# Criss-cross attention: a transposed half kept and turned on GpSimd, statistics moved into attention, column logits issued in the join, attention transfers of eight rows

**Trace summary.** The page is one execution under the profiler, slowest core; times in us unless marked ns, Lnnn a source line. Parts: engine busy times, 40 slices in busy tenths (PEclk is TensorE's granted clock), DMA queues, the critical chain, the costliest instruction groups (busy, mean ns, idle before and its releaser), DMA issues.

```text
span 4016.8 us, 80516 instructions
## 1 busy us (share of the span) xinstructions
PE 3198.6 (80%) x26268; PEld 2108.6 (52%) x26268; DVE 2124.6 (53%) x3288; ACT 1267.3 (32%) x3106; POOL 2144.7 (53%) x2004
## 2 busy tenths in 40 slices
PE   0899977677699996866669999576767999876766
PEld 0344446666544444756644444475654444466665
DVE  8667688222366668622246766852224555693222
ACT  0233336222133334722203333462221333363222
POOL 0789830444488981044458988014446898503444
PEclk9999988666699997976669999797667999977666
DMA  9677720999967771299987776149997555307999
GB/s 364 222 234 236 234 90 27 341 342 343 357 211 229 240 229 43 93 340 347 350 313 225 241 228 214 34 142 350 348 345 245 153 160 152 109 24 270 358 353 341
DMA packets 892069, 951.64 MB, mean 237 GB/s; under 512 B 45920, under 2 KB 571232, under 8 KB 891232
## 3 DMA queue, kind: packets, MB, share of 16 engines
q1 hardware_dynamic: 552944, 680.64, 51.7%
q10 hardware_dynamic: 338928, 268.76, 19.9%
HBM read 678.71 MB, written 270.53 MB: 236 GB/s over the span
## 4 chain that ended last, share of the span: by engine, by line
PE 53%; DMA 24%; DVE 10%; issue 6%; ACT 3%; POOL 2%; SPq 2%; DVEq 0%; ACTq 0%; POOLq 0%
PE banks L451 49%; DMA region_w<-v_scratch 13%; DMA region_w<-x_dram 6%; POOL region_c L430 2%; DMA feed_tiles<-v_scratch 2%; DVE region_b L896 2%; DVE region_c L904 2%; DMA region_a<-x_dram 2%; DVE region_c L926 2%; PE banks L476 1%; DVE region_b L998 1%; SPq L382 1%; ACT region_c L713 1%; SPq L385 1%; ACT region_c L727 1%
## 5 line engine op out<-in xcount | busy, mean ns | idle before, releaser
L451 PE MATMUL banks<-region_w,region_b 128*128 128x512 f16 x6144 | 1408.8, 380 | 8.9 <-issue 8.9
L430 POOL TENSOR_TENSOR region_c<-region_c,region_w 128x512 f32<-128x512 f32 x368 | 464.6, 1263 | 1431.2 <-ACT region_c L727 1147.3
L1011 DVE SCALAR_TENSOR_TENSOR region_c<-banks,region_c 128x512 f32<-128x512 f32 x512 | 354.1, 692 | 1180.8 <-PE banks L451 705.8
L451 PEld LDWEIGHTS banks<-region_w,region_b 128*128 128x128 f16 x6144 | 596.4, 98 | 722.4 <-issue 45.4
L451 PE MATMUL banks<-region_b,region_w 128*128 128x128 f16 (+1 forms) x6144 | 674.8, 271 | 128.3 <-DMA region_w<-v_scratch 57.9
L451 PE MATMUL banks<-region_a,region_w 128*128 128x128 f16 x4416 | 494.4, 294 | 280.4 <-DMA region_w<-v_scratch 279.8
L451 PEld LDWEIGHTS banks<-region_b,region_w 128*128 128x128 f16 x6144 | 445.2, 104 | 330.7 <-issue 132.1
L451 PEld LDWEIGHTS banks<-region_a,region_w 128*128 128x128 f16 x4416 | 404.1, 135 | 369.9 <-DMA region_w<-v_scratch 291.5
L409 POOL TENSOR_SCALAR region_b<-region_b,vectors 128x512 f32<-128x512 f32 x496 | 561.4, 1143 | 25.6 <-POOL region_b L404 25.6
L866 DVE SCALAR_TENSOR_TENSOR region_b<-banks,region_b 128x512 f16<-128x512 f32 x512 | 352.3, 688 | 408.6 <-ACT region_b L658 404.7
L658 ACT ACTIVATE region_b<-banks 128x512 f16<-128x512 f32 x512 | 306.9, 599 | 824.1 <-PE banks L451 824.1
(11 more groups left out here) (109 smaller groups left out, 3774.3 us busy)
## 6 DMA issues: line engine op xcount, KB each, us to landing
region_b<-x_dram SPq DMA_DIRECT2D x224, 1024.0 KB, 6.8
region_w<-v_scratch SPq DMA_DIRECT2D x752, 256.0 KB, 4.8
v_scratch<-region_b ACTq DMA_DIRECT2D x128, 1024.0 KB, 9.1
out_dram<-region_c ACTq DMA_DIRECT2D x512, 256.0 KB, 5.2
region_w<-x_dram SPq DMA_DIRECT2D x368, 256.0 KB, 5.3
feed_tiles<-v_scratch SPq DMA_DIRECT2D x272, 256.0 KB, 5.1
feed_tiles<-x_dram SPq DMA_DIRECT2D x144, 256.0 KB, 5.3
region_a<-x_dram SPq DMA_DIRECT2D x16, 2048.0 KB, 15.3
```

Source lines behind the costliest of these rows:

```text
L430: nc.gpsimd.tensor_tensor(part, part, x_feed[t], ALU.add).then_inc(x_added, 1)
L451: last = pe.matmul(dst, left[a](k), right[c](k), start=(at == 0), stop=(at == len(passes) - 1))
L1011: nc.vector.scalar_tensor_tensor(out=part, in0=bank4[:, s].rearrange("p (r n) -> p r n", r=R), scalar=ATT_DOWN, in1=part, op0=ALU.mult, op ...
```

**Starting point.**

- median of 3 runs: 4020.07 us (4019.47 to 4029.04)
- the profiled execution: 4018.6 us, span 4016.8 us
- busy: PE, DVE, POOL, ACT: 3198.6, 2124.6, 2144.7, 1267.3 us
- mean DMA rate over the span: 237 GB/s, 951.64 MB moved

**Computes.**

```
x: (4, 512, 128, 128) float32
n = group_norm(x, 32 groups, eps 1e-5)          # no scale, no shift
q, k = Wq n + bq, Wk n + bk                     # 64 channels each
v = Wv n + bv                                   # 512 channels
e_row = einsum('bchw,bchi->bihw', q, k)
e_col = einsum('bchw,bcjw->bjhw', q, k), with -inf where j == h
a_row, a_col = softmax over the 256 entries of (e_row, e_col)
out = x + einsum('bihw,bchi->bchw', a_row, v) + einsum('bjhw,bcjw->bchw', a_col, v)
```

**Change tried.**

- The low half of k is turned once for each image, by GpSimd, into 16 tiles that are kept until the column logits are done: three in the work space, eight in the feed tiles (which grow), five in the weights' region. VectorE's `turn_k_low`, which did this twice for each image, is gone.
- Three units of column logits have their products issued before the join's results are there, and the masking term is one matmul for four columns.
- What is left of the next image's statistics after its sums, which stood in the column-score stage and the join, runs in the first attention chunk.
- 10 instead of 12 score groups take the path with the subtraction on VectorE.
- Attention loads and stores units of eight rows or columns through six feed tiles, instead of four through seven. A transfer is 512 KB instead of 256 KB; the feed holds 3 MB instead of 1.75 MB.

```diff
-    FEED = 7
+    FEED = 6
+    FR = 8
...
-        k_low_pairs = region_c[:, 0:H * W // 2].bitcast(I32).rearrange("p (h j) -> p h j", h=H)
+        k_low_pairs = c16[:, 0:H * W].rearrange("p (h j e) -> p h j e", h=H, e=2)
...
-        k_low_turned = [carve(UR * P // 2) for _ in range(AHEAD + 1)]
+        KEPT = 3
+        k_low_cols = [carve(UR * P // 2).bitcast(F16) for _ in range(KEPT)]
...
-        VT = R * 2 * P
-
-        IN_W = 5
-        assert IN_W * VT <= WLEN and IN_W + 2 == FEED and VT == 2 * PIX
+        VT = FR * 2 * P
+
+        IN_W = 2
+        assert IN_W * VT <= WLEN and IN_W + 4 == FEED
         feed = ([region_w[:, t * VT:(t + 1) * VT] for t in range(IN_W)] +
-                [feed_tiles[:, t * PIX:(t + 1) * PIX].bitcast(F16) for t in range(FEED - IN_W)])
-        v_feed = [t.rearrange("p (r t c) -> p r t c", r=R, t=2) for t in feed]
+                [feed_tiles[:, t * FR * W:(t + 1) * FR * W].bitcast(F16) for t in range(FEED - IN_W)])
+        TURN = UR * P
+        k_low_cols += [feed_tiles[:, j * TURN // 2:(j + 1) * TURN // 2].bitcast(F16) for j in range(4 * FR * W * 2 // TURN)]
+        k_low_cols += [region_w[:, j * TURN:(j + 1) * TURN] for j in range(WLEN // TURN)]
+        assert len(k_low_cols) == UNITS
...
-        SHIFTED = [u for u in range(NG) if u % 8 in (1, 3, 6)]
+        SHIFTED = [u for u in range(NG) if u % 16 in (1, 4, 7, 10, 13)]
...
-        MEANS_AT, MOMENTS_AT, SQUARES_AT, VARIANCES_AT = (NG // 8 * j for j in (1, 2, 4, 5))
...
+        NF = NG // PER
+        STORED = 16 * NF // S
...
+                sp.wait_ge(logit_done, (b * 2 + 1) * UNITS)
...
+                pool.wait_ge(qk_ready, (b + 1) * NG)
+                stand(pool, "pool")
+                for n in range(UNITS):
+                    if n == KEPT:
+                        pool.wait_ge(v_done, V_AHEAD + (b + 1) * NG * R)
+                        stand(pool, "pool")
+                    nc.gpsimd.tensor_copy(k_low_cols[n],
+                                          k_low_pairs[:, :, n * UR // 2:(n + 1) * UR // 2, :].rearrange("p h j e -> p j h e")
+                                          ).then_inc(k_low_ready, 1)
...
-                        t = wait_feed(pool, m, "x", 0, u)
+                        if u % PER == 0:
+                            t = wait_feed(pool, m, "x", 0, u // PER)
                         part = acc[:, u * R:(u + 1) * R, :].rearrange("p r w -> p (r w)")
-                        nc.gpsimd.tensor_tensor(part, part, x_feed[t], ALU.add).then_inc(x_added, 1)
+                        nc.gpsimd.tensor_tensor(part, part, x_feed[t][:, u % PER * PIX:(u % PER + 1) * PIX], ALU.add
+                                                ).then_inc(x_added, 1)
...
-                        pe.wait_ge(k_low_ready, b * 2 * UNITS + turn + 1)
+                        pe.wait_ge(k_low_ready, b * UNITS + turn + 1)
                     for r in range(R):
-                        q, kh, kl = column(u * R + r, turn)
+                        q, kh, kl = column(u * R + r)
...
-                    if more and u == MEANS_AT:
-                        group_means(b + 1)
-                    if more and u == SQUARES_AT:
-                        group_variances(b + 1)
...
+                def place(d, u, r):
+
+                    return unit_pair(d, u)[:, r // R, (r % R) * P:(r % R + 1) * P]
+
                 def scores(d, u, r):
-                    if d == 1 and r == 0:
-                        pe.wait_ge(k_low_ready, (b * 2 + 1) * UNITS + u + 1)
-                    q, kh, kl = column(u * UR + r, UNITS + u) if d == 1 else (t[:, u * UR + r, :] for t in by_row)
-                    dst = unit_pair(d, u)[:, r // R, (r % R) * P:(r % R + 1) * P]
-                    pe.matmul(dst, kh, q, start=True, stop=False)
+                    q, kh, kl = column(u * UR + r) if d == 1 else (t[:, u * UR + r, :] for t in by_row)
+                    dst = place(d, u, r)
+                    if d == 1 and r % R == 0:
+                        pe.matmul(unit_pair(d, u)[:, r // R, :], ident_b[:],
+                                  far_b[:].unsqueeze(1).broadcast_to([P, R, P]), start=True, stop=False)
+                    pe.matmul(dst, kh, q, start=(d == 0), stop=False)
                     pe.matmul(dst, kl, q, start=False, stop=False)
-                    if d == 1:
-                        pe.matmul(dst, ident_b[:], far_b[:], start=False, stop=False)
                     return dst
+
+                for u in range(PAIRS):
+                    for r in range(UR):
+                        scores(1, u, r)
...
-                        dst, row = scores(1, u, r), u * UR + r
+                        row = u * UR + r
                         for part in range(3):
-                            last = pe.matmul(dst, ident_b[:, row:row + 1].to_broadcast([P, P]),
-                                             neg_l3[1][:, part, :], start=False, stop=(part == 2))
+                            last = pe.matmul(place(1, u, r), ident_b[:, row:row + 1].to_broadcast([P, P]),
+                                             neg_l3[1][:, part, :], start=False,
+                                             stop=(part == 2 and r % R == R - 1))
...
-                            dst = scores(d, u, r)
+                            dst = place(d, u, r) if d == 1 and u < PAIRS else scores(d, u, r)
...
+                            if u % PER == 0:
+                                t = wait_feed(pe, b * KC + c, "v", d, u // PER)
...
+                            if stats and d == 1 and u == NG - 1:
+                                group_means(b + 1)
+                            if stats and d == 0 and u == NG // 4:
+                                group_variances(b + 1)
+
+                chunk(0, more)
+                with pe.Fori(1, KC) as c:
+                    chunk(c, False)
...
-                if more:
-                    stat_logs(b + 1)
-                    stat_roots(b + 1)
...
-                    for u in range(NG):
-                        s = u % S
-                        act.wait_ge(bank_free[s], b * BANK_ALL + BANK_PROJ + BANK_SCORE + (c * 2 + 1) * NT + u // S + 2)
-                        act.dma_start(out_chunk[b][c][:, u * R:(u + 1) * R, :], acc[:, u * R:(u + 1) * R, :]
-                                      ).then_inc(acc_out[s], 16)
+                    for f in range(NF):
+                        for u in range(f * PER, (f + 1) * PER):
+                            act.wait_ge(bank_free[u % S],
+                                        b * BANK_ALL + BANK_PROJ + BANK_SCORE + (c * 2 + 1) * NT + u // S + 2)
+                        act.dma_start(out_chunk[b][c][:, f * FR:(f + 1) * FR, :], acc[:, f * FR:(f + 1) * FR, :]
+                                      ).then_inc(acc_out[f % S], 16)
+                        if stats and f == 3 * NF // 4:
+                            stat_logs(b + 1)
+                            stat_roots(b + 1)
...
-                def turn_k_low(turn):
-
-                    n = turn % UNITS
-                    pairs = slice(n * UR // 2, (n + 1) * UR // 2)
-                    nc.vector.tensor_copy(
-                        k_low_turned[turn % (AHEAD + 1)].bitcast(I32).rearrange("p (j h) -> p j h", j=UR // 2),
-                        k_low_pairs[:, :, pairs].rearrange("p h j -> p j h")).then_inc(k_low_ready, 1)
...
-                        turn_k_low(ahead)
...
-                    if more and u == 1:
-                        stat_means(b + 1)
-                    if more and u == MOMENTS_AT:
-                        stat_moments(b + 1)
-                    if more and u == VARIANCES_AT:
-                        stat_variances(b + 1)
...
-                for n in range(AHEAD + 1):
-                    turn_k_low(UNITS + n)
...
-                        if d == 1 and u > 0 and u + AHEAD < UNITS:
-                            turn_k_low(UNITS + u + AHEAD)
...
+                    if stats:
+                        stat_means(b + 1)
+                        stat_moments(b + 1)
...
+                        if stats and u == NG // 2:
+                            stat_variances(b + 1)
+                    if stats:
+                        stat_scales(b + 1)
```

More of the change, by code:

```diff
@@ L86, in criss_cross_program @@
         bv_s, norm_scale, norm_bias = (vectors[:, 3 + j * KC:3 + (j + 1) * KC] for j in range(3))
-        feed_tiles = sb("feed_tiles", [P, 2 * PIX], F32)
+        feed_tiles = sb("feed_tiles", [P, 4 * FR * W], F32)
         small = sb("small", [P, 12, KC], F32)
+        bn_sums = sb("bn_sums", [P, KC * NG * 6], F32)
         qk_rows = region_a[:].rearrange("p (h t w) -> p h t w", h=H, t=2)
@@ L130, in criss_cross_program @@
         qk_wide = carve(PIX)
-        bn = carve(KC * NG * 6).rearrange("p (k g s) -> p k g s", k=KC, g=NG)
+        bn = bn_sums[:].rearrange("p (k g s) -> p k g s", k=KC, g=NG)
         p_wide = [carve(UR * P) for _ in range(NS)]
-        k_low_turned = [carve(UR * P // 2) for _ in range(AHEAD + 1)]
+        KEPT = 3
```

(95 more changed lines are left out.)

**Outcome.** Change in run time: -4.0%.

The change takes the kernel from 4023.18 us to 3864.95 us (median of 4 runs, 3856.98 to 3869.01); the ratio is 0.9603, 95% interval 0.9582 to 0.9624 (the plain quotient of the two medians is 0.9607). The profiled execution took 3864.48 us, with a span of 3862.7 us.

A forecast was written before the change was run, and what follows sets the result against it. VectorE was taken to bound the column scores and logits, and transfers attention. About 25 us an image, 100 us in all, plus some 20 us in attention gave 3900 us, range 3840 to 3985, with 0.82 for faster.

The forecast's parts named there:

- the attention term: Attention, limited by transfers: a deeper feed against a longer tail gains 1 to 1.5 us for each of 16 chunks, some 20 us.
- A longer tail: End of an attention chunk: larger last stores lengthen the tail, set against a deeper feed that hides more of the dip.
- The term for scores and logits: Column scores and logits: work leaving VectorE saves about 30 us an image, about 25 stay after give-backs, 100 us in all.
- Column logits: Column logits: with VectorE's work gone they meet ScalarE and TensorE, so 3 us an image of the saving is given back.
- The turn on GpSimd: Column scores: a GpSimd copy of 1024 elements takes about 1.6 us, 16 take 25 us, hidden behind the scores.
- the slower case: GpSimd's copies take 5 us or more, column scores about 80 us, chunk ends 5 us more: about 4050 us, chance 0.12.

**Why the prediction was right in sum and wrong in its parts.**

The forecast was 3900 us, 3840 to 3985, and faster; 3865 us came. The likeliest time was off by 35 us of a gain of 158. Its two terms missed in opposite directions, 100 us forecast for scores and logits against 82 measured, and 20 us for attention against 72. That part of one error took off part of the other was luck.

**The main cause is the deeper feed of the attention stage.** Twelve feed tiles of 256 KB instead of seven, as the only change to the kernel before apart from the smaller scratch for DMA descriptors that makes their room, took it from 4018.5 to 3921.9 us, a gain of 97 us. In the changed kernel, with its units put back to four rows, the step from seven tiles to twelve took 3967.8 to 3858.4 us, 109 us. All the rest of the change, with the old units and seven tiles, gained 52 us (ratio 0.9874, 0.9858 to 0.9891).

**The step that failed: the attention term, 20 us, was mis-sized.** The prediction looked at the middle of a chunk's row part, where 383 GB/s moved already, and at the dip at its end, and took 1 to 1.5 us a chunk for a deeper feed against a longer tail. Over 16 chunks attention fell by 72 us, 4.5 a chunk, and by 92 us, 5.8 a chunk, with the deeper feed alone in the kernel before. Averaged over the chunks, the 4.5 us are 2.5 in the column part and 3.3 in the row part, less 1.3 that a chunk's start became longer.
- The column part was not looked at. The time from ScalarE's first to its last move of a column unit was 25.1 us before and 22.5 after, near the 22 us that 32 moves of 0.69 us take. With twelve tiles as the only change it was 22.7 us, and the DMA moved 362 GB/s through these parts where it had moved 316.
- The row part, from VectorE's first to its last addition, fell from 65.0 to 61.7 us. The end of the chunk, where the prediction saw the gain, is there: between 9 and 1 us before a chunk gives way to the next of its image, the rate rose from 294 GB/s to 408 on average, and the last quarter of the additions became 1.5 us shorter. The other three quarters gave 1.9 us more, although the rate had been 351 to 381 GB/s there. With twelve tiles as the only change that dip stays (297 GB/s), and the row part is as short, 61.7 us, by its first quarter.
- SyncE's queue stood waiting for a tile, and the prediction did not look at it: in the first image's attention of the kernel before, its loads of x waited 84.6 us in 109 waits for TensorE to free one, against 1.1 us with twelve tiles.

A longer tail was foreseen, and the time is there. From the start of a chunk to ScalarE's first write, which waits for the last stores of the chunk before, 4.9 us pass on average instead of 3.6. But the larger stores are only a part of it: with units of four rows back in the changed kernel it is 4.2 us with seven tiles and 4.6 with twelve, so half of the lengthening or more comes from something else that no run took apart.

**Larger units are not the cause.** With the same 3 MB in units of four rows the changed kernel takes 3858.4 us, no more than the 3865.0 with units of eight. With only four tiles of 512 KB, 2 MB, it takes 4062.0 us, slower than the kernel before (ratio 1.0106, 1.0088 to 1.0124). The Trainium skill (DMA: Bandwidth & Descriptors, section Bandwidth) gives the rule "Batch DMAs to ≥1 MiB for ≥75% of peak", by which, taken for a stream of transfers, 512 KB should beat 256 KB. The runs here do not agree: with enough tiles the two sizes take the same time, and four of the larger tiles are slower than seven of the smaller.

**The term for scores and logits, 100 us, was too large: the traces give 82** (52.9 up to the join, 27.6 from there to attention, 1.6 at the start). About 6 of the 27.6 come with the units of eight rows and not with the logits' own edits: with units of four put back, this stretch takes 252 to 253 us in all instead of 245.6. The mechanism was right: VectorE is the limit of the column scores, and the time goes where its work goes. In the first image the first copy of the scores to the first step of the join takes 61.5 us instead of 73.9. About 20 us of VectorE's work left that stretch (19 copies at a pitch of 0.65 us, 5 us of statistics, two groups' subtractions and sums), and two things gave 8 back.
- Most of VectorE's remaining copies take about 1.55 us instead of 0.74 while GpSimd copies, 5 us an image; the prediction allowed 3 for that.
- At the join VectorE now waits 2.9 us; the three copies that stood there had cost nothing, since TensorE's transposes were waiting for ScalarE's last sums. In both kernels the first step of the join comes 1.1 to 1.2 us after the last of these sums ends.

A mean duration of 742 ns was also too much for a copy. Successive copies overlap, and their pitch was 0.65 us, so the 94.3 us of busy time were about 83 us of VectorE's time.

**Column logits: right.** The prediction gave back 3 us an image for the next limit, TensorE, which was busy for 31.1 of 34 us there. After the change TensorE is busy for 28.0 of 30.5 us, and the stage of logits is shorter by 27.6 us over four images.

**The turn on GpSimd: right, and small.** GpSimd's 16 copies of an image take 20 us where 25 had been worked out, and hide behind the scores. The condition of the slower case, 5 us or more for a copy, did not come; nor did the other one, 5 us more at each chunk's end. The 4050 us of that case are given without a sum: 8 us more in the scores of each of four images and 5 us at each of 16 chunk ends would be 112 us over 4020, before any gain. With the same 16 kept copies made by VectorE, the kernel took 3880.5 us, some 16 to 22 us more than with GpSimd. Doing the turn once and keeping it saves 16 copies an image, 42 us over the run by an estimate from the pitch of 0.65 us, so that would be the larger part; no run kept the second turn with all else changed.

**What stays open.** The kernel with all edits but the feed spends 1585.1 us in attention, 20 us more than the kernel before with the same tiles and units, and it lies in the second to fourth chunk of each image. With twelve tiles of 256 KB the two agree within 3 us. Which edit costs this under a shallow feed was not tried.

**What to carry to other kernels.**

In a stage limited by transfers, look at what the queue of loads itself waits for. If it waits for a buffer to be freed, try more buffers before larger ones, and reckon with what is left to be on its way when those in use are taken off: by that figure, 1.0, 1.25, 2.0 and 2.5 MB, the four variants of the changed kernel come in the order of their times, 4062, 3968, 3865 and 3858 us. The sum of the queue's waits is a sign and not a measure: it was 725 us at 3865 us, and 693 at 3968. A high rate in the middle of a stage says little about its other parts, so read the rate part by part, and compare stretches at the same place in a stage before and after. Work moved from the limiting engine to GpSimd was not free while both copied within SBUF, 5 us an image here: count the slower copies of the engine that was to be helped.

**What the runs showed of the hardware.**

- VectorE's int32 copies within SBUF took up to 1583 ns instead of 740 while GpSimd copied within SBUF, and its reductions from PSUM kept their 0.68 us. GpSimd's copies took about 1.54 us there instead of 1.05. With the same turn made by VectorE and GpSimd idle in that stretch, no copy of q and k took more than 771 ns. The Trainium skill (SBUF — State Buffer, section Who interferes with whom) says that VectorE and GpSimd share a pair of ports, that copies in a two-port mode take it, that the second to come is blocked for the whole instruction, and that a reduction never contends on this chip. The trace agrees in which instructions are slowed, the copies and not the reductions; no run shows in which mode the copies ran. Where both copied without a break, four of VectorE's took 6.01 us, 1.50 us for one of each engine. Strict turns at the pitches that they have alone, 0.65 and 1.01 us, would take 1.66, so the block is nearly and not exactly borne out.
- The mean granted clock of TensorE rose from 0.841 to 0.906 with the change, but it does not order the times. The changed kernel with units of four rows and twelve tiles had 0.870 and was no slower than with units of eight at 0.906. In a stretch of the row part of the kernel before, TensorE ran at 0.50, the 1.2 GHz level, and was busy for 5.11 of 8 us while the DMA share was 1.09: there transfers set the pace.
- Transfers of 256 KB were enough for 406 GB/s over 8 us in the column part of a chunk, and for 381 over the whole of it, once there were twelve tiles to keep them coming; with seven tiles the same transfers gave 334 and 323.
